# A decoder kernel's first two turns laid out anew: maxima in row strips, a masked bias table, three weight remainders moved

## The chip, the cores and the metric

The kernel runs as one program on one core of a Trainium2 chip. The metric is the device time of one execution in microseconds (us). Three runs of the kernel before took 1294.16, 1295.29 and 1297.60 us; their median is 1295.29 us.

## The reference, cut to what matters

Three blocks follow each other on x of shape (16, 256, 256): 16 batches of 256 rows of 256 columns.

1. Self-attention with 16 heads of 16 columns. Queries and keys are divided by their length, a bias that depends on head and distance is added, only earlier positions count (`causal = pos[None, :] - pos[:, None] < 0`), then softmax, the values, Wo, and a hidden layer of 1024 with relu (W1, W2).
2. Cross-attention with 8 heads of 32 columns against `ctx_1024`, and a hidden layer of 1024 (`ffn_w1`, `ffn_w2`).
3. A choice of one of 8 experts per row by the nearest centroid, and that expert's hidden layer.

```python
bias = rel_bias[bucket]                       # by distance and head
attn = (q @ k + bias) * scale                 # per head
attn = where(causal, attn, -1e6); attn = softmax(attn)
```

The kernel computes exp(score) and multiplies it by a table `eb` = exp(bias − the largest bias that the row can see), which is zero where the position is masked. The table is the same for all 16 batches and is made once, at the beginning.

## The kernel before, in words

The program is written engine by engine, each with its own ordered list of work; the engines meet only at semaphores. Every engine works strictly in its written order, and so does SP, which issues the DMAs: a wait at the head of a list holds all that stands behind it.

**Turns.** The attention blocks run as a software pipeline over `PHASES` (line 138). Stage P takes the statistics of x of one batch, A is self-attention with its hidden layer, B the cross-attention, D the hidden layer behind it, C the routing. Turn 0 runs P alone, turn 1 P and A, turn 2 P, A and B, turn 3 P, A, B and D; turns 4 to 15 run all five. The experts' tiles follow. The change concerns turns 0 to 3.

**The bias table.** TensorE spreads the bias by distance into bank 0; VectorE copies it into `bd` (L1448), SP writes it 16 times to DRAM and reads it back shifted, so that `eb` holds each head's bias by row and column (L645 to L651). The running maximum over distance (`top_rows`, L1456) is spread over all partitions by `spread_tops` (L1616): two products of 128 contracted rows for each of eight rounds, in two banks by turns, and ScalarE copies each round out (`copy_tops`, L718). Four rounds stand ahead of turn 1, four in its middle. VectorE subtracts them from `eb` in four groups of four heads (`subtract_maxima`, L1143), ScalarE takes the exponential of each group (`bias_exp`, L726), and GpSimd sets the masked part to zero with two selections for each group (`mask_bias`, L957).

**Scores of self-attention.** In each turn TensorE makes the scores of a head, ScalarE their exponential (L857), VectorE multiplies by `eb` (L1358), and TensorE multiplies by the values, four heads at a time (`weigh`). `PLAN` (line 77) gives the order that all engines keep: scores of heads 0 to 3, weigh group 0, heads 4 to 11, weigh group 1, and so on. Ahead of the scores TensorE turns queries and keys; VectorE copies the queries out (L1347) and ScalarE the keys (L833).

**The weights' two parts.** From turn 3 on, the weights w11 (stage D), w01 and w02 (stage A) are used as a rounded part and a remainder. Both are made in turn 2, for n = 0, 1, 2 in the order `SPLIT` = w11, w01, w02. ScalarE rounds into a buffer (`round_aside`, L732), SP writes the buffer to DRAM, VectorE overwrites it with the remainder (`low_parts`, L1155), SP writes that too (L683 to L687). There are two buffers, so n = 2 uses that of n = 0 again:

```python
if n == 2:                                    # round_aside, ScalarE, L737
    act.wait_ge(s_low_out[SPLIT[0]], 16)      # remainder of n = 0 is in DRAM
```

In turn 2, ScalarE's `round_aside((2,))` stands at L881, directly ahead of the copy of stage A's turned rows (`A.z`, L885), from which stage A's hidden layer starts. VectorE's `low_parts((0,))` stands ahead of the score plan (L1350), `low_parts((1,))` behind the addition of the attention's output (L1370), `low_parts((2,))` ahead of stage A's last addition (L1418). SP loads the remainder of w11 for use in turn 3 at L697, behind all six writes; TensorE's first product of stage D in turn 3 waits for it (L1759). SP loads the three rounded parts at the beginning of turn 3 (L672).

Of the kernel before, what the change touches and what calls it, by code (L numbers as in the profile page):

```python
# [33 lines left out]


# [35 lines left out]


def b_s(*heads):
    return ("score", "B", heads)

# [6 lines left out]


DRAIN_PLAN = [("lengths", "C", 0)] + [("out", "D", n) for n in range(6)]


def plan_of(turn):
    return DRAIN_PLAN if turn.first == B + 2 else PLAN


def _banks():


# [31 lines left out]

# [13 lines left out]

class Turn:


# [22 lines left out]

# [4 lines left out]


def _build(nc, d, ctx):
# [6 lines left out]

# [4 lines left out]

# [9 lines left out]

# [5 lines left out]

# [25 lines left out]

# [19 lines left out]
    s_exp, s_masked, s_tp2 = sem("bias_exp"), sem("bias_masked"), sem("toeplitz_second_half_read")  # L248
    s_w = sem("weights_scaled")
    s_fold = sem("bias_through_hidden_weights")  # L250

# [46 lines left out]

# [4 lines left out]

# [39 lines left out]


    def doubles(stack, sizes, wanted):

# [24 lines left out]

# [23 lines left out]


# [19 lines left out]

    def flat(ap):
        return ap.rearrange("p a b -> p (a b)")

# [11 lines left out]

# [45 lines left out]


# [47 lines left out]

# [3 lines left out]

# [20 lines left out]

# [30 lines left out]

# [23 lines left out]

    PAIRS = TILES_MAX // 2


# [18 lines left out]

    @block.sync
    def _(sp):
# [7 lines left out]

# [22 lines left out]
        def turn(it):  # L664
            if it.first == B + 1:
                load_experts()
            if it.first == SPLIT_FROM:
                for name in SPLIT:
                    sp.wait_ge(s_low_out[name], 16)
                full(sp, Turn(SPLIT_FROM - 1, 0), "A.out")  # L670
                for name in SPLIT:
                    sp.dma_start(flat(weight_hi[name][:]).bitcast(F32), hi_of[name].ap()).then_inc(s_round[name], 16)  # L672
# [9 lines left out]
            if it.first == SPLIT_FROM - 1:  # L682
                for n, name in enumerate(SPLIT):  # L683
# [3 lines left out]
                    sp.dma_start(low_of[name].ap(), made_low[n % 2].bitcast(F32)).then_inc(s_low_out[name], 16)  # L687
            if "A" in it.stages and it.first >= SPLIT_FROM:
# [17 lines left out]

    @block.scalar
    def _(act):  # L710
# [7 lines left out]
        def copy_tops(rounds):  # L718
            for n in rounds:
                act.wait_ge(s_top_full, n + 1)  # L720
                pair = bias_max[n // 4][:, 2 * (n % 4):2 * (n % 4) + 2]
                copy(pair, bank[TOP_BANKS[n % 2]][:].rearrange("p (h s) -> p h s", s=S)).then_inc(s_top, 1)

        copy_tops(range(4))

        def bias_exp():  # L726
            for q in range(H0 // GROUP):
                act.wait_ge(s_eb, 2 * q + 2)
# [23 lines left out]
        def turn(it):  # L752
# [24 lines left out]
            if A:  # L777
                if it.first == 1:
                    copy_tops(range(4, 8))
# [37 lines left out]
            if A:  # L817
# [3 lines left out]
                if it.first == 1:  # L821
                    bias_exp()
# [8 lines left out]
            for t in range(T):  # L831
                if A:
# [9 lines left out]
            for what, st, n in plan_of(it):  # L842
# [10 lines left out]
                for head in n if what == "score" else ():  # L853
                    ps = full(act, it, f"{st}.s{head}")
# [56 lines left out]

# [21 lines left out]

    @block.gpsimd
    def _(pool):
# [18 lines left out]
        def mask_bias():  # L957


            for q in range(H0 // GROUP):  # L960
                pool.wait_ge(s_exp, q + 1)
                heads = slice(GROUP * q, GROUP * q + GROUP)
                for at in (P, S):
                    part = eb[:, heads, at:at + P]
# [1090 lines left out]
```

## Time and profile before

| What | Value |
|---|---|
| Median of three runs | 1295.29 us |
| Span of the profiled execution | 1292.8 us (its own device time is not listed; the median lies 2.5 us above its span) |
| TensorE busy | 1185.8 us, 92% |
| VectorE busy | 845.0 us, 65% |
| ScalarE busy | 626.6 us, 48% |
| GpSimd busy | 417.6 us, 32% |
| TensorE busy in the second slice of 32 us | 4 tenths, at half the clock |

The span goes from the first to the last instruction. The page cuts it into 40 slices of 32 us; TensorE is at 9 tenths in all slices from the fifth on, save one at the change to the experts. The first four slices (0 to 129 us) are at 5, 4, 8 and 7 tenths; they hold turns 0 to 2.

### The profile page before, as it was taken

What the parts mean: (1) busy time and instruction counts of PE and PEld (TensorE: products, weight loads), DVE (VectorE), ACT (ScalarE), POOL (GpSimd) and SP (SyncE); (2) the same over time, 40 slices, a digit from 0 to 9 for tenths busy, and PEclk for the clock granted to TensorE, in tenths of its full rate; (3) what the DMA queues carried; (4) which work ended last, traced back from release to release, by engine and by line L of the source; (5) the groups of instructions that cost most, each with busy time, mean ns of one, the idle gap of its engine ahead of it and who ended that gap; (6) DMA issues with size and microseconds to landing.
All of it is one profiled execution on the core that took longest, in us unless ns stands there. A gap on an engine that the chain in (4) does not pass through costs nothing.

```text
span 1292.8 us, 29943 instructions
## 1 busy us (share of the span) xinstructions
PE 1185.8 (92%) x9698; PEld 945.4 (73%) x9699; DVE 845.0 (65%) x2166; ACT 626.6 (48%) x1296; POOL 417.6 (32%) x711
## 2 busy tenths in 40 slices
PE   5487999999999999999999999999999726999998
PEld 3274778787777878787877778787877614888886
DVE  4727668677777777786777777776865664333332
ACT  3427355564647474655646474746553541222222
POOL 2310314142322314141423223141502413555554
PEclk9598999999999999999999999999999856999999
DMA  8502530303030321303030312213037401222221
GB/s 267 142 1 115 228 115 17 116 16 114 16 114 28 102 81 49 128 18 114 16 114 16 114 39 90 86 44 130 9 115 271 169 33 37 73 70 77 68 77 46
DMA packets 51769, 112.30 MB, mean 87 GB/s; under 512 B 7333, under 2 KB 38863, under 8 KB 44944
## 3 DMA queue, kind: packets, MB, share of 16 engines
q1 hardware_dynamic: 45456, 96.81, 22.0%
q0 software_dynamic: 5616, 14.43, 3.8%
q10 hardware_dynamic: 656, 0.52, 0.1%
q8 instruction: 25, 0.41, 0.1%
q14 instruction: 16, 0.13, 0.0%
HBM read 89.72 MB, written 22.94 MB: 87 GB/s over the span
## 4 chain that ended last, share of the span: by engine, by line
PE 75%; DVE 12%; ACT 5%; issue 5%; POOL 1%; DMA 1%; SPq 0%; DVEq 0%; ACTq 0%; POOLq 0%
PE bank L1601 68%; PE bank L1636 3%; DVE a_p L1358 2%; PE bank L1802 2%; ACT shared L862 2%; PE bank L1983 1%; ACT a_p L857 1%; DVE up_low L1168 1%; PE bank L1950 1%; DVE b_ql L1258 1%; DVE a_split L1285 1%; DVE a_split L1286 1%; DVE a_split L1284 1%; DVE a_ss L1295 1%; POOL shared L975 1%
## 5 line engine op out<-in xcount | busy, mean ns | idle before, releaser
L1601 PE MATMUL bank<-shared 128*128 128x256 f32 (+4 forms) x1728 | 319.1, 375 | 25.0 <-DVE shared L1528 12.2
L1601 PEld LDWEIGHTS bank<-shared 128*128 128x128 f32 (+2 forms) x1728 | 220.1, 166 | 85.5 <-issue 31.3
L1358 DVE TENSOR_TENSOR a_p<-a_p,eb 128x385 f32<-128x385 f32 x256 | 125.9, 555 | 74.2 <-ACT a_p L857 74.2
L1039 POOL TENSOR_SCALAR a_rz<-a_ms 128x2 f32<-128x2 f32 x16 | 3.1, 192 | 405.5 <-ACT a_sq L889 405.5
L857 ACT ACTIVATE a_p<-bank 128x385 f32<-128x385 f32 x256 | 105.1, 503 | 42.7 <-PE bank L1601 42.6
L1564 DVE TENSOR_TENSOR shared<-bank,shared 128x512 f32<-128x512 f32 x39 | 27.0, 691 | 94.1 <-ACT shared L924 94.1
L862 ACT ACTIVATE shared<-bank 128x512 f32<-128x512 f32 x128 | 66.1, 602 | 36.1 <-PE bank L1601 36.1
L1321 DVE TENSOR_REDUCE shared<-bank 128x2 f32<-128x512 f32 x128 | 79.4, 682 | 1.2 <-PE bank L1601 1.2
L1019 POOL TENSOR_TENSOR a_split<-a_sq,a_split 128x256 f16<-128x256 f32 x64 | 42.8, 700 | 103.0 <-ACT a_split L807 103.0
L1601 PE MATMUL bank<-down,shared 128*128 x312 | 73.7, 379 | 0.8 <-ACT shared L926 0.8
L1601 PEld LDWEIGHTS bank<-down,shared 128*128 128x128 f32 x312 | 59.0, 189 | 10.0 <-issue 1.0
L1601 PE MATMUL bank<-a_p,a_v 128*32 128x256 f32 (+1 forms) x1024 | 58.5, 347 | 7.9 <-DVE a_p L1358 6.2
L924 ACT ACTIVATE shared<-bank 128x512 f32<-128x512 f32 x39 | 23.3, 597 | 85.1 <-PE bank L1601 85.1
L1601 PE MATMUL bank<-w_low,a_hT_hi 128*128 128x256 f32 x224 | 62.9, 281 | 0.0
L1601 PE MATMUL bank<-w_hi,a_hT_low 128*128 128x256 f32 x224 | 62.6, 279 | 0.0
L1601 PE MATMUL bank<-w_hi,a_hT_hi 128*128 128x256 f32 x224 | 62.5, 279 | 0.0
L1091 POOL DMA_INDIRECT out_rows<-shared x39 | 39.5, 1013 | 70.6 <-DVE shared L1574 62.9
L975 POOL TENSOR_TENSOR shared<-shared,mhalf 128x2 f32<-128x2 f32 x80 | 58.1, 726 | 12.7 <-POOL shared L1007 6.6
L1601 PE MATMUL bank<-w0qk,a_xnT 128*128 128x512 f32 x128 | 60.0, 612 | 0.7 <-ACT a_xnT L750 0.7
L1601 PE MATMUL bank<-d_qT_hi,w_hi 128*128 128x256 f32 x256 | 58.1, 309 | 1.8 <-DVE d_qT_low L1179 1.8
L895 ACT ACTIVATE a_hT_hi<-bank 128x512 fp32r<-128x512 f32 x56 | 33.6, 599 | 52.8 <-PE bank L1601 52.8
L1601 PE MATMUL bank<-up_hi,m_xhi 128*128 x156 | 53.0, 421 | 0.3 <-issue 0.3
(251 smaller groups left out, 2928.9 us busy)
## 6 DMA issues: line engine op xcount, KB each, us to landing
w_low<-low_w SPq DMA_DIRECT2D x44, 1024.0 KB, 4.8
up<-in_L_ffn_up_w SPq DMA_DIRECT2D x8, 1024.0 KB, 14.4
x_in<-in_x SPq DMA_DIRECT2D x16, 256.0 KB, 2.7
shared<-in_ctx SPq DMA_DIRECT2D x16, 256.0 KB, 3.0
rows_x<-shared SPq DMA_DIRECT2D x16, 256.0 KB, 5.9
rows_skip<-shared SPq DMA_DIRECT2D x16, 256.0 KB, 6.2
down<-in_L_ffn_down_w SPq DMA_DIRECT2D x8, 512.0 KB, 12.4
toep<-a_hT SPq DMA_DIRECT2D x1, 3072.0 KB, 10.2
```

Source lines behind the costliest of these rows:

```text
L857: nc.scalar.activation(a_p[:, head % NPA], ps[:, 0:SCOLS], ACT.Exp).then_inc(e_sem(f"A.s{head}"), 1)
L862: nc.scalar.activation(b_p[:, head % NPB].rearrange("p t s -> p (t s)"), ps[:], ACT.Exp).then_inc(e_sem(f"B.s{head}"), 1)
L895: nc.scalar.activation(flat(a_hT_hi[:, 2 * n:2 * n + 2]), ps[:], ACT.Relu).then_inc(sig["a_hhi"], 1)
L975: pool.tensor_tensor(out, in_, mhalf[:, 0:out.shape[-1]], ALU.pow).then_inc(sig[name], 1)
L1019: ins = pool.tensor_tensor(a_split[:, t, H0:, slot, :], hat[:, H0:], a_split[:, t, H0:, 0, :], ALU.subtract)
L1091: pool.indirect_dma_start(out=d["out"], out_offset=bass.IndirectOffsetOnAxis(ap=m_token[:, u], axis=0), in_=m_out[:, u], in_offset=None, b ...
L1321: dve.tensor_reduce(b_nm[:, n // 4, :, n % 4, 0:1], ps[:].rearrange("p (m s) -> p m s", s=S), AX_X, ALU.max, negate=True).then_inc(e_sem(f ...
L1358: tt(a_p[:, n_ % NPA], a_p[:, n_ % NPA], eb[:, n_], ALU.mult).then_inc(sig["a_p"], 1)
L1564: tt(m_h[:, u], bank[2 + 2 * u][:], m_sg[:, u], ALU.mult).then_inc(mig[u]["m_h"], 1)
L1601: return mm(out, lhsT=lhsT, rhs=rhs, start=first, stop=last, **kw)
L1636: ins = nc.tensor.transpose(ps[:, c * S + t * P:c * S + (t + 1) * P], x[:, t, c * P:(c + 1) * P], ident[:])
L1802: ins = nc.tensor.transpose(ps[:, g * P:(g + 1) * P], a_split[:, t, h:h + 2].rearrange("p h s d -> p (h s d)"), ident16[:])
```

## The change

- `spread_tops` becomes 16 products of 32 contracted rows, four at a time in the four 32-row strips of the array, into eight banks without a wait between them, all ahead of turn 1. They wait for the centroid norms (banks 1 and 2), and ScalarE's eight copies stand ahead of turn 1 as well. `turn(Turn(0, 0))`, the statistics of batch 0, moves ahead of the small chains and the weight scaling on VectorE.
- `bd` is filled with −1e30 in place of zero and its entry for distance 0 stays so; the exponential then gives zero there, and the eight selections on GpSimd go.
- `subtract_maxima` for groups 0, 1 and 2 is laid between VectorE's query copies; group 3 goes to GpSimd. `bias_exp` is spread: group 0 where all four were, group 1 between the two key copies, group 2 ahead of head 2, group 3 ahead of head 6.
- Turn 1 has a plan of its own with two score groups ahead of the weighing.
- In turn 2 `round_aside((0,))` moves behind the four split copies; `low_parts` 0, 1 and 2 move to the places behind the addition of the attention's output, behind the statistics of x, and to the end of the turn. SP loads the rounded w11 already in turn 2.

```diff
-TOP_BANKS = (3, 7)
+TOP_PAIRS = (0, 2, 4, 6, 1, 3, 5, 7)
+TOP_BANKS = (3, 4, 5, 6, 7, 0, 1, 2)
+MASKED = -1.0e30
+FIRST_PLAN = [a_s(0, 1), a_s(2, 3), a_s(4, 5), a_s(6, 7), ("weigh", "A", 0), a_s(8, 9), a_s(10, 11), ("weigh", "A", 1)]
+FIRST_PLAN += [a_s(12, 13), a_s(14, 15), ("weigh", "A", 2), ("weigh", "A", 3), ("norm", "A", 0), ("norm", "A", 1)]
...
+    def subtract_maxima(eng, q):
+        eng.wait_ge((s_tp, s_tp2)[q // 2], 16 * T)
+        eng.wait_ge(s_top, len(TOP_PAIRS))
...
+        eng.tensor_tensor(eb[:, heads, S:S + P], eb[:, heads, P:S], top[:, :, 0:P], ALU.subtract).then_inc(made, 1)
+        eng.wait_ge(made, before + 1)
+        eng.tensor_tensor(eb[:, heads, 0:S], eb[:, heads, 0:S], top, ALU.subtract).then_inc(made, 1)
...
-                for name in SPLIT:
+                for name in SPLIT[1:]:
                     sp.wait_ge(s_low_out[name], 16)
...
                     sp.dma_start(low_of[name].ap(), made_low[n % 2].bitcast(F32)).then_inc(s_low_out[name], 16)
+                    if n == 0:
+                        sp.dma_start(flat(weight_hi[name][:]).bitcast(F32), hi_of[name].ap()).then_inc(s_round[name], 16)
...
-        copy_tops(range(4))
+        for n, at in enumerate(TOP_PAIRS):
+            act.wait_ge(s_top_full, n + 1)
+            pair = bias_max[at // 4][:, 2 * (at % 4):2 * (at % 4) + 2]
+            copy(pair, bank[TOP_BANKS[n]][:].rearrange("p (h s) -> p h s", s=S)).then_inc(s_top, 1)
...
-            if it.first == SPLIT_FROM - 1:
-                round_aside((0,))
             if A:
                 for t in range(T):
                     taken(act, it, f"A.qk{t}")
...
+            if it.first == SPLIT_FROM - 1:
+                round_aside((0,))
...
+                if it.first == 1 and t == 1:
+                    bias_exp((1,))
...
+                    if it.first == 1 and head in (2, 6):
+                        bias_exp((2 if head == 2 else 3,))
...
+            subtract_maxima(pool, H0 // GROUP - 1)
-                    pool.affine_select(out=part, in_=part, compare_op=ALU.is_gt, fill=0.0, base=0,
-                                       pattern=[[0, GROUP], [1, P]], channel_multiplier=-1).then_inc(s_masked, 1)
...
-            if it.first == 1:
-                subtract_maxima()
             if A:
                 for t in range(T):
+                    if it.first == 1:
+                        subtract_maxima(dve, t)
                     ps = full(dve, it, f"A.q{t}")
...
-            if it.first == SPLIT_FROM - 1:
-                low_parts((0,))
+            if it.first == 1:
+                subtract_maxima(dve, 2)
...
             if it.first == SPLIT_FROM - 1:
-                low_parts((1,))
+                low_parts((0,))
...
+            if it.first == SPLIT_FROM - 1:
+                low_parts((1,))
...
-            if it.first == SPLIT_FROM - 1:
-                low_parts((2,))
...
+            if it.first == SPLIT_FROM - 1:
+                low_parts((2,))
...
-        dve.memset(bd, 0.0).then_inc(s_bd, 1)
+        dve.memset(bd, MASKED).then_inc(s_bd, 1)
+        turn(Turn(0, 0))
...
+        pe.wait_ge(s_cent, 3)
+        for half in range(2):
+            for odd in range(2):
+                for n in range(4):
+                    at = 4 * half + n
+                    h = 2 * TOP_PAIRS[at] + odd
+                    rows = slice(32 * n, 32 * n + 32)
+                    row = ident[rows, COPIES * h:COPIES * h + 1].to_broadcast([32, P])
+                    ins = product(bank[TOP_BANKS[at]][:, odd * S:odd * S + S], row, top_rows[rows])
```

## Rows read from the trace of the kernel before

**Rows 1.** Page: chain that ended last by engine, and one DMA issue.
```profile
PE 75%; DVE 12%; ACT 5%; issue 5%; POOL 1%; DMA 1%; SPq 0%; DVEq 0%; ACTq 0%; POOLq 0%
...
w_low<-low_w SPq DMA_DIRECT2D x44, 1024.0 KB, 4.8
```

**Rows 2.** Chain of waits, 0 to 60 us: start, duration, what.
```profile
17.37 1.10 ACT a_xl L906 x2
...
31.75 1.16 DVE eb L1151
...
42.10 1.48 ACT eb L730
...
45.55 0.49 PE bank L1601 x3
...
56.37 1.97 DVE a_p L1358 x4
```

**Rows 3.** Timeline, all engines, 0 to 130 us: start, duration, instructions, idle before.
```profile
11.14 0.17 DVE L1471 TENSOR_SCALAR shared<-bank 128x8 f32<-128x8 f32 x1 [1.11 <-PE bank L1601]
...
12.66 0.74 DVE L1191 BATCH_NORM_STATS2 a_st<-x_in 128x6 f32<-128x256 f32 x2
13.05 0.59 ACT L722 COPY shared<-bank 128x512 f32<-128x512 f32 x1 [4.46 <-PE bank L1601]
...
14.75 0.59 ACT L722 COPY shared<-bank 128x512 f32<-128x512 f32 x1 [1.12 <-PE bank L1601]
...
19.91 3.70 PE L1601 MATMUL bank<-w0qk,a_xnT 128*128 128x512 f32 x8 [0.67 <-ACT a_xnT L750]
...
36.10 2.28 POOL L965 TENSOR_SCALAR_AFFINE_SELECT eb<-eb 128x512 f32<-128x512 f32 x2 [1.06 <-ACT eb L730]
...
41.99 1.27 DVE L1347 COPY a_qk<-bank 128x1024 f16<-128x1024 f16 x2
...
43.66 1.22 POOL L965 TENSOR_SCALAR_AFFINE_SELECT eb<-eb 128x512 f32<-128x512 f32 x2 [0.34 <-ACT eb L730]
...
51.18 3.18 ACT L857 ACTIVATE a_p<-bank 128x385 f32<-128x385 f32 x8 [3.48 <-PE bank L1601]
```

**Rows 4.** Timeline of GpSimd, 90 to 175 us: an addition of 512 columns.
```profile
135.40 1.27 POOL L1043 TENSOR_TENSOR x_keep<-x_keep,a_xl 128x512 f32<-128x512 f32 x1
```

**Rows 5.** Timeline of VectorE, 108 to 152 us.
```profile
110.22 2.29 DVE L1160 TENSOR_TENSOR made<-shared,made 128x2048 fp32r<-128x2048 f32 x1 [2.22 <-DMA rounded_w<-made]
...
130.97 2.28 DVE L1160 TENSOR_TENSOR a_hT_low<-w,a_hT_low 128x2048 fp32r<-128x2048 f32 x1
...
150.77 0.73 DVE L1199 TENSOR_SCALAR shared<-shared 128x256 f32<-128x256 f32 x2 [1.14 <-POOL shared L975]
```

**Rows 6.** Timeline of TensorE, 100 to 175 us.
```profile
114.54 1.51 PE L1601 MATMUL bank<-a_p,a_v 128*32 128x256 f32 x16 [1.40 <-DVE a_p L1358]
...
154.45 0.49 PE L1601 MATMUL bank<-d_qT_hi,w_hi 128*128 128x256 f32 x2
```

**Rows 7.** Timeline of ScalarE, 110 to 135 us.
```profile
113.14 2.06 ACT L862 ACTIVATE shared<-bank 128x512 f32<-128x512 f32 x4 [2.22 <-PE bank L1601]
...
126.49 1.93 ACT L739 CAST made<-w 128x2048 fp32r<-128x2048 f32 x1
133.00 0.59 ACT L750 COPY a_xnT<-bank 128x512 f32<-128x512 f32 x1 [4.57 <-PE bank L1636]
```

**Rows 8.** DMA issues, 132 to 146 us: last number is us from issue to landing.
```profile
low_w<-a_hT_low SPq DMA_DIRECT2D x1, 1024.0 KB, 3.9
...
w_low<-low_w SPq DMA_DIRECT2D x1, 1024.0 KB, 7.6
```

**Rows 9.** Stretches: length, busy (x) of PE, PEld, DVE, ACT, POOL; clock, DMA.
```profile
62.00:66.00 4.00, 3.78 (x8) 2.52 (x8) 2.15 (x6) 0.00 (x0) 0.00 (x0) 0.50 0.00 0
...
109.00:111.00 2.00, 0.48 (x8) 0.17 (x7) 0.78 (x1) 1.90 (x5) 0.00 (x0) 0.94 0.14 57
111.00:114.00 3.00, 2.08 (x32) 1.82 (x32) 3.00 (x5) 0.86 (x2) 0.00 (x0) 0.50 0.22 90
```

More of the change, by code:

```diff
@@ L81 @@
 PLAN += [("out", "D", 5), ("weigh", "B", 1), ("norm", "A", 0), ("norm", "A", 1), ("norm", "B", 0), ("norm", "B", 1)]
+FIRST_PLAN = [a_s(0, 1), a_s(2, 3), a_s(4, 5), a_s(6, 7), ("weigh", "A", 0), a_s(8, 9), a_s(10, 11), ("weigh", "A", 1)]
+FIRST_PLAN += [a_s(12, 13), a_s(14, 15), ("weigh", "A", 2), ("weigh", "A", 3), ("norm", "A", 0), ("norm", "A", 1)]
 DRAIN_PLAN = [("lengths", "C", 0)] + [("out", "D", n) for n in range(6)]
 def plan_of(turn):
+    if turn.first == 1:
+        return FIRST_PLAN
     return DRAIN_PLAN if turn.first == B + 2 else PLAN
@@ L627, in tile_steps @@
         body(PAIRS, 1, 0, 0)
+    def subtract_maxima(eng, q):
+        eng.wait_ge((s_tp, s_tp2)[q // 2], 16 * T)
+        eng.wait_ge(s_top, len(TOP_PAIRS))
+        heads = slice(GROUP * q, GROUP * q + GROUP)
+        top = bias_max[q // 2][:, GROUP * (q % 2):GROUP * (q % 2) + GROUP]
+        made, before = (s_eb, 2 * q) if q < H0 // GROUP - 1 else (s_eb_last, 0)
+        eng.tensor_tensor(eb[:, heads, S:S + P], eb[:, heads, P:S], top[:, :, 0:P], ALU.subtract).then_inc(made, 1)
+        eng.wait_ge(made, before + 1)
+        eng.tensor_tensor(eb[:, heads, 0:S], eb[:, heads, 0:S], top, ALU.subtract).then_inc(made, 1)
     @block.sync
@@ L716, in _, with bias_exp @@
         nc.scalar.activation(lam[:, 1:2], lam[:, 0:1], ACT.Exp, scale=-1.0).then_inc(s_lam, 1)
[L718 to L722, printed above, removed]
-        copy_tops(range(4))
-        def bias_exp():
-            for q in range(H0 // GROUP):
-                act.wait_ge(s_eb, 2 * q + 2)
+        for n, at in enumerate(TOP_PAIRS):
+            act.wait_ge(s_top_full, n + 1)
+            pair = bias_max[at // 4][:, 2 * (at % 4):2 * (at % 4) + 2]
+            copy(pair, bank[TOP_BANKS[n]][:].rearrange("p (h s) -> p h s", s=S)).then_inc(s_top, 1)
+        def bias_exp(which):
+            for q in which:
+                act.wait_ge(*((s_eb, 2 * q + 2) if q < H0 // GROUP - 1 else (s_eb_last, 2)))
                 part = eb[:, GROUP * q:GROUP * q + GROUP, 0:S + P]
@@ L1447, in _ @@
         dve.wait_ge(s_pe_setup, 1)
-        dve.tensor_copy(bd[:, P:P + S], bank[0][:, 0:S]).then_inc(s_bd, 1)
+        dve.tensor_copy(bd[:, P + 1:P + S], bank[0][:, 1:S]).then_inc(s_bd, 1)
         dve.wait_ge(s_bd, 2)
@@ L1478, in _ @@
         dve.wait_ge(s_const, CONSTS)
-        turn(Turn(0, 0))
         each(dve, turn, skip=1)
@@ L1614, in _ @@
         ins.then_inc(s_pe_setup, 1)
-        def spread_tops(rounds):
-            for n in rounds:
-                if n >= 2:
-                    pe.wait_ge(s_top, n - 1)
-                for h in (2 * n, 2 * n + 1):
-                    row = ident[:, COPIES * h:COPIES * h + 1].to_broadcast([P, P])
-                    ins = product(bank[TOP_BANKS[n % 2]][:, h % 2 * S:h % 2 * S + S], row, top_rows)
-                ins.then_inc(s_top_full, 1)
         pe.wait_ge(s_bmax, 2 + T)
-        spread_tops(range(4))
-        pe.wait_ge(s_w, C)
         pe.wait_ge(s_cent, 3)
+        for half in range(2):
[6 more added lines that the diff above has]
+                    ins = product(bank[TOP_BANKS[at]][:, odd * S:odd * S + S], row, top_rows[rows])
+                    if odd:
+                        ins.then_inc(s_top_full, 1)
+        pe.wait_ge(s_top, len(TOP_PAIRS))
         def transposes(it, job, x):
@@ L1743, in turn @@
             if A:
+                if it.first == 1:
+                    pe.wait_ge(s_w, C)
                 taken(pe, it, "A.xn")
@@ L1768, in turn @@
                 rows_out(it, "A.v", a_xnT, w0v)
-                if it.first == 1:
-                    spread_tops(range(4, 8))
-                    pe.wait_ge(s_top, 8)
             def rough(jobs):
```

25 lines of the change are left out of this document (5 added, 20 removed).

## The prediction

> **What bounds the kernel now.** I read the page first. In its chain that ended last TensorE holds 75% of the span and VectorE 12% [rows 1]. From the fifth slice of 32 us on TensorE is busy throughout, so time can be won or lost in the first 130 us alone, and a delay there moves all that follows by the same amount. The chain of waits over the first 60 us [rows 2] then shows what sets the end of turn 1. At 31.75 us VectorE begins four groups of subtractions; the exponential of the last starts at 42.10, and the first score product only at 45.55. From there to the last multiplication by the table (56.37 + 1.97 = 58.34) there are four rounds of score, exponential, multiplication and weighing, one behind the other. The timelines [rows 3 to 7] give the durations. Turn 2 was read for what each waiting instruction holds back in its engine's order, SP's list included.
>
> **Opening.** The strips start when the centroid norms are ready: 11.14 + 0.17 [rows 3], later by the statistics of batch 0 that now stand ahead on VectorE (0.74 [rows 3], with the two aggregates an estimated 1.0). That makes 12.4 us. In the trace one round of two products took 14.75 − 13.05 = 1.70 us, from copy to copy [rows 3]. If four strips run side by side, the first bank is full one such round later, at 14.1. ScalarE's eight copies follow. Four evictions of 512 columns took 2.06 us [rows 7], so eight take 4.1, and `a_xl` starts at 18.2 and not at 17.37 [rows 2]: **+0.8**. The norms that `a_xl` also needs come earlier than before, so the copies decide. Bounds: 0 if a round takes half as long, as at the full clock; +5.0 if strips run one after another (eight rounds, an estimated three at 1.70 and five at half that, end at 21.8, the last copy at 22.4). I take the middle one, the round as it was measured.
>
> The gap that this leaves on TensorE (about 15.9 to 19.4) may cost `A.qk` the full clock. These eight instructions took 3.70 us [rows 3]; at half speed for that long 1.8 us more. From 109 to 111 us TensorE was busy for 0.48 us at 0.94, from 111 to 114 it was granted 0.50 [rows 9]; whether the clock is up by 16 us in the new order is not shown. Bounds 0 and +1.8; I take **+0.9**. The four rounds that leave the middle of turn 1 I cost at nothing: there they lay beside VectorE's chain of inverse lengths, for which ScalarE has to wait anyway. Were that cover not there, the four evictions' 2.1 us [rows 7] could be won.
>
> **Turn 1.** Before, 31.75 to 45.55 is 13.8 us. A group took (42.10 − 31.75)/4 = 2.6. After: two groups and one query copy of 0.64 [rows 3] reach 37.6; the exponential of group 1 takes 1.48 [rows 2], 39.1; the second key copy some 0.95 (two of them fill 43.58 to 45.55 [rows 2]), 40.1; the first score at 40.25: −5.3. From there ScalarE sets the pace: 16 exponentials at 3.18/8 = 0.40 [rows 3], two table groups at 1.48, half a microsecond to the first one and some 1.4 of waiting for slots that the weighing frees, 11.3; the last multiplication ends half a microsecond later. So 11.8 against 12.8: −1.0 more, together −6.2.
>
> Against it stands group 3 on GpSimd. An addition of 512 columns takes it 1.27 us [rows 4]; 1024 columns are estimated at twice that, 2.5. Two selections took 2.28 us beside VectorE's subtractions and 1.22 when VectorE copied from PSUM [rows 3]: the two engines take turns at something. GpSimd comes free at about 35.1, just when VectorE starts group 1, and these two instructions can hold group 1 and 2 back by 0 to 2.9 us on the path. I take 1.7, since who comes first is open: **−4.5**, between −6.2 and −3.3. By the Trainium skill (page "SBUF — State Buffer", section "Who interferes with whom") a VectorE instruction with two SBUF inputs and a GpSimd instruction that reads SBUF exclude each other for the whole instruction. The selections' two durations agree; by the rule alone the term is −3.3 if GpSimd comes first and about −5.3 if VectorE does. The masking that goes costs nothing either way: the selections were behind VectorE's own subtractions.
>
> **Turn 2, scores.** `low_parts((0,))` waited for its DMA and ran 110.22 to 112.51 ahead of the table multiplications; weighing of group 0 began at 114.54, 1.40 us after TensorE was free [rows 5, 6]. ScalarE's first exponential of the B scores at 113.14 [rows 7] shows when those were done. With the multiplications in time, weighing starts there: **−1.4**, between 0 (what follows is held elsewhere) and −3.0 (the half clock of 111 to 114 [rows 9] ends sooner too). Moving `round_aside((0,))` behind the split copies brings nothing: ScalarE has the same work to do before the key copies, which come as late as before.
>
> **Turn 2, the wait that replaces it.** `round_aside((2,))` on ScalarE still waits until the remainder of w11 is in DRAM, and `A.z`'s copy stands right behind it. That remainder is now made where w01's was: 130.97 to 133.25 [rows 5]. Its DMA was 3.9 us from issue to landing from this place [rows 8]: 137.2. Then the rounding, 1.93 [rows 7], and `A.z` starts at 139.1 in place of 133.00 [rows 7]: **+6.1**. TensorE's hidden layer of stage A waits for it and nothing else is left to it in that turn, so no cover. Bounds 5.6 (rounding and copy overlapping) and 6.8 (two more megabyte transfers are issued right behind). TensorE stands still for over 6 us; between 62 and 66 us it ran dense products at 0.50 for 4.0 us [rows 9], which gives away 2 us. I take **+1.6**, bounds 0 and 2.
>
> **Turn 3, first product of stage D.** `low_parts((2,))` is now VectorE's last work in turn 2, behind `b_xl` (150.77 + 0.73 = 151.50, +2.29 = 153.8 [rows 5]). SP writes that remainder, and only behind it issues the load of w11's remainder, about 154.2. It landed 7.6 us after issue in the same pairing [rows 8]; 161.8 against D's first product at 154.45 [rows 6], 7.3 late. As the old load shared its last microseconds with three more, I take **+6.8**; 4.5 if it is as quick as the median of all such loads, 4.8 us [rows 1]; 7.3 at most. VectorE's own delay of 2.29 at that place lies beneath this wait. Half clock once more: **+1.6**, bounds 0 and 2. That rounded w11 comes earlier brings nothing, since D's first product did not wait for it.
>
> **Sum.** 0.8 + 0.9 − 4.5 − 1.4 + 6.1 + 1.6 + 6.8 + 1.6 = +11.9. On the profiled span of 1292.8 that is 1304.7. The median of the runs lies 2.5 above that span, so I expect **1307.0 us**.
>
> **The rivals.**
> - *The remainder of w11 is back in time* (only the first wait shows). For it: such loads do land in 4.8 us elsewhere. Against: issue alone comes at 154.2, 0.2 before it is needed. 1307.0 − 6.8 − 1.6 = 1298.6.
> - *Neither round trip reaches the path; faster.* Place: ScalarE's wait ahead of `A.z`. It decides at the moment when the remainder lands: were that before 131, `A.z` would still follow the turned rows at 133.00. Then 1298.6 − 6.1 − 1.6 = 1290.9. Against it: the remainder is computed only from 130.97 on.
> - *The clock does not fall* in the three gaps: 1307.0 − 0.9 − 3.2 = 1302.9. For it: 0.94 was still granted from 109 to 111 us. Against: 62 to 66 us.
> - *The strips do not run side by side*: the opening costs 5.0 in place of 0.8, 1311.2. No row shows full-precision products in row strips.
>
> **How the numbers follow.** What a measurement of this kernel can tell from no change is about 0.3%, 3.9 us: 1291.4 to 1299.2. My forecast with its own spread in turn 1 has 58%, the steady clock 13%, the strips in a row 10%, the first wait alone 10%, neither wait 6%; 3% is left for both gains and losses that I have not seen. Faster: the neither-case and a little, 7%. Within: most of the first-wait case, 9%. Slower: 84%. The low ends of all terms sum to +0.9, the high ends to +21.7; all at once is unlikely, so the range goes from the first-wait case, 1298, to the strips' case with a slow load, 1313.
>
> **What would show it.** In the trace after: `A.z`'s copy on ScalarE released by a rounding that itself waited about 9 us or more for a DMA; TensorE idle some 6 us there, with 0.50 behind it; a second idle stretch of 5 to 7 us ahead of D's first product in turn 3, released by the load of the remainder; the first score about 4 us earlier in the chain and the last multiplication of turn 1 likewise; strips' products in four banks overlapping; GpSimd's two subtractions well above 3.8 us together. The prediction is wrong if either of the two idle stretches is missing, or if turn 1 wins more than 7 us.

## The result: 1315 us, 1.4% slower

The changed kernel took a median of 1315.05 us (1311.9 to 1316.16), the kernel before, beside it on the same chip, 1296.44 us (1294.16 to 1298.52). The ratio is 1.0138, with a 95% interval of 1.0119 to 1.0158. The forecast was 1307.0 us with a range of 1298 to 1313: the sign came as predicted, the time lies 2.05 us above the range, and the loss is 18.6 us where 11.9 were expected.

The page of the profiled execution after, with the span, the chain that ended last, for [rows 1], and one group of instructions:

```profile
span 1314.1 us, 29937 instructions
...
PE 74%; DVE 12%; ACT 5%; issue 5%; DMA 2%; POOL 1%; DVEq 0%; SPq 0%; ACTq 0%; POOLq 0%
...
L1521 PE MATMUL bank<-d_qT_hi,w_hi 128*128 128x256 f32 x256 | 58.5, 311 | 8.1 <-DMA w_low<-low_w 6.6
```

The span grew from 1292.8 to 1314.1. The chain as a whole hardly changed (DMA went from 1 to 2%), and the last row alone names a culprit: stage D's products, which had to wait 6.6 us for the load of the remainder. The rest has to be read from the timeline. Its columns are start, duration, engine, line, operation and count, and in brackets the idle time before it with its releaser; L581 and L583 are the two instructions of `subtract_maxima`, L678 `bias_exp`, L687 `round_aside`:

```profile
12.56 3.79 PE L1521 MATMUL bank<-a_hT,ident 32*128 32x256 f32 x32 [0.35 <-DVE shared L1396]
...
14.63 4.01 ACT L672 COPY shared<-bank 128x512 f32<-128x512 f32 x8 [5.93 <-PE bank L1521]
...
18.45 1.16 ACT L855 ACTIVATE a_xl<-x_in,a_sc 128x256 f32<-128x256 f32 x2
...
19.75 1.09 PE L1554 MATMUL bank<-ident,a_xl 128*128 128x128 f32 x4 [3.40 <-ACT a_xl L855]
...
21.61 5.43 PE L1521 MATMUL bank<-w0qk,a_xnT 128*128 128x512 f32 x8 [0.77 <-ACT a_xnT L698]
...
35.09 1.15 DVE L581 TENSOR_TENSOR eb<-eb,shared 128x512 f32<-128x512 f32 x1
...
38.35 1.18 POOL L581 TENSOR_TENSOR eb<-eb,shared 128x512 f32<-128x512 f32 x1
38.38 1.70 DVE L581 TENSOR_TENSOR eb<-eb,shared 128x512 f32<-128x512 f32 x1
...
39.61 2.50 POOL L583 TENSOR_TENSOR eb<-eb,shared 128x1024 f32<-128x1024 f32 x1
40.11 3.08 DVE L583 TENSOR_TENSOR eb<-eb,shared 128x1024 f32<-128x1024 f32 x1
...
43.71 0.68 DVE L581 TENSOR_TENSOR eb<-eb,shared 128x512 f32<-128x512 f32 x1
...
44.42 1.22 DVE L583 TENSOR_TENSOR eb<-eb,shared 128x1024 f32<-128x1024 f32 x1
...
45.75 0.83 PE L1521 MATMUL bank<-a_qk 64*128 64x256 f16 x8 [6.27 <-ACT a_qk L698]
...
67.82 9.69 PE L1521 MATMUL bank<-a_xnT,w 128*128 128x256 f32 x32 [0.68 <-ACT a_xnT L698]
...
116.27 1.51 PE L1521 MATMUL bank<-a_p,a_v 128*32 128x256 f32 x16
...
135.97 0.34 SPq L639 DMA_DIRECT2D low_w<-made  x1
...
140.87 1.90 ACT L687 CAST made<-w 128x2048 fp32r<-128x2048 f32 x1 [11.56 <-DMA low_w<-made]
142.67 0.58 ACT L698 COPY a_xnT<-bank 128x512 f32<-128x512 f32 x1
...
143.30 9.50 PE L1521 MATMUL bank<-a_xnT,w 128*128 128x256 f32 x32 [7.65 <-ACT a_xnT L698]
...
173.27 0.76 PE L1521 MATMUL bank<-d_qT_hi,w_hi 128*128 128x256 f32 x2 [6.59 <-DMA w_low<-low_w]
```

For the row at 67.82 the kernel before has the first of these two lines; the second is its granted clock at that time, with the columns of the table further below:

```profile
67.97 7.17 PE L1601 MATMUL bank<-a_xnT,w 128*128 128x256 f32 x32 [0.68 <-ACT a_xnT L750]
...
66.00:68.00 2.00, 0.69 (x5) 0.45 (x5) 1.46 (x5) 0.67 (x2) 0.00 (x0) 0.91 0.00 0
```

Read beside [rows 2 to 7], the delay against the kernel before builds up as follows: `a_xl` 1.1 us late; the first subtraction 3.3; the first score 0.2 (45.75 against 45.55); the hidden layer of turn 1 takes 9.69 us in place of 7.17, and at the beginning of turn 2 the delay is 3.2; `A.z`'s copy 9.7 late (142.67 against 133.00), behind a rounding that itself waited 11.56 us for a DMA; stage D's first product 18.8 late (173.27 against 154.45). At the last copy ahead of the scores of turn 3 it is 21.3, and it stays there to the end.

The same table of stretches as [rows 9] (length, busy time of PE, PEld, DVE, ACT, POOL with counts, then the granted clock, DMA share and GB/s), from after:

```profile
56.00:58.00 2.00, 0.68 (x20) 0.28 (x12) 2.00 (x5) 0.80 (x3) 0.00 (x0) 1.00 0.01 4
...
60.00:62.00 2.00, 0.54 (x1) 0.50 (x2) 1.90 (x6) 0.00 (x0) 0.00 (x0) 0.50 0.00 0
...
72.00:74.00 2.00, 2.00 (x9) 1.69 (x8) 0.00 (x0) 0.23 (x1) 1.59 (x6) 0.76 0.01 4
...
136.00:142.00 6.00, 0.00 (x0) 0.00 (x0) 2.37 (x9) 1.13 (x1) 0.00 (x0) 0.65 0.93 281
142.00:146.00 4.00, 2.70 (x6) 2.18 (x7) 0.00 (x0) 2.05 (x6) 1.77 (x3) 0.50 0.92 346
...
166.00:173.00 7.00, 0.68 (x6) 0.37 (x4) 5.89 (x20) 1.07 (x2) 0.00 (x0) 0.92 0.94 339
173.00:176.00 3.00, 2.73 (x13) 2.76 (x14) 0.00 (x0) 0.00 (x0) 0.00 (x0) 0.50 1.03 434
```

The clock's 1.00 is 2.4 GHz and 0.50 is 1.2 GHz. TensorE does nothing from 136 to 142 and next to nothing from 166 to 173, and each time it resumes at 0.50. In turn 1 the clock is up at 56 to 58, during the last weighings, and lost again by 60 to 62, where TensorE waits 2.81 us for VectorE's normalisation; from there to 72.9 us the output projection and the first 5 us of the hidden layer run at 0.50. In the kernel before the clock comes up once, at 66.4 us, ahead of the hidden layer.

### The profile page after: what moved, and what is told of

It reads as the page before. It is cut to its first block, busy times and chain, and to the rows that moved or that the text cites. A ratio compares the mean times of both kernels' runs of the same rounds, so it can differ in the third digit from the quotient of the medians.

```text
span 1314.1 us, 29937 instructions
## 1 busy us (share of the span) xinstructions
PE 1191.6 (91%) x9698; PEld 948.8 (72%) x9699; DVE 844.4 (64%) x2164; ACT 624.8 (48%) x1296; POOL 412.8 (31%) x705
## 4 chain that ended last, share of the span: by engine, by line
PE 74%; DVE 12%; ACT 5%; issue 5%; DMA 2%; POOL 1%; DVEq 0%; SPq 0%; ACTq 0%; POOLq 0%
PE bank L1521 67%; PE bank L1554 3%; PE bank L1717 2%; DVE a_p L1279 2%; ACT shared L811 2%; PE bank L1896 1%; ACT a_p L806 1%; DVE up_low L1091 1%; PE bank L1863 1%; DVE a_split L1207 1%; DVE a_split L1206 1%; DVE a_ss L1216 1%; DVE a_split L1205 1%; DVE b_ql L1180 1%; POOL shared L915 1%
## 5 line engine op out<-in xcount | busy, mean ns | idle before, releaser
L734 ACT ACTIVATE shared<-bank,shared 128x256 f32<-128x256 f32 x64 | 30.3, 473 | 50.8 <-PE bank L1521 50.8
## 6 DMA issues: line engine op xcount, KB each, us to landing
toep<-a_hT SPq DMA_DIRECT2D x1, 3072.0 KB, 10.3
```

The costliest lines, as they stand in the source:

```text
L734: nc.scalar.activation(b_hT[:, 2 * n], ps[:, 0:S], ACT.Relu, bias=b11[:, 2 * n:2 * n + 1])
```

## Experiments

All of them do the whole computation. "After" is the changed kernel; each median is given with that of the kernel before on the same chip. The runs used several chips, and the median of the kernel before lay between 1296.19 and 1298.16 us on them, so a difference between two runs on different chips is good to about 2 us only.

### Which half of the change costs what

**first_turns_only**: after, with the roundings, remainders and loads of turns 2 and 3 put back where they were.

```diff
+            if it.first == SPLIT_FROM - 1:
+                low_parts((0,))
             for what, st, n in plan_of(it):
...
             if it.first == SPLIT_FROM - 1:
-                low_parts((0,))
+                low_parts((1,))
             if Bb:
                 ps = full(dve, it, "B.wo")
...
+            if it.first == SPLIT_FROM - 1:
+                low_parts((2,))
             if A:
                 ps = full(dve, it, "A.out")
```

> The changed kernel with the weights' remainders made where they were before (turns 2 and 3 as before). Theory: the two DMA round trips cost 18.1 us of the profile's 21.3 and go with it; what is left is what stood at the scores of turn 2 in the profile after, 3.2 us late, so the time is about 1299.5 us (1296.4 + 3.2). Rival, the recorded sum: turns 0 and 1 win 2.8 us, so 1293.6.

1298.96 us against 1296.19; ratio 1.0017 (1.0005 to 1.0029). The new opening and turn 1 do not win anything: 2.8 us are lost, where the recorded sum has 0.8 + 0.9 − 4.5 = −2.8. The profiled execution, one of the two quickest (1295.32), has the hidden layer of turn 1 at the full clock and starts it 0.7 us earlier than before (67.27 against 67.97). Turn 2 takes even this back:

```profile
114.52 1.51 PE L1519 MATMUL bank<-a_p,a_v 128*32 128x256 f32 x16 [1.99 <-DVE a_p L1279]
...
155.82 0.48 PE L1519 MATMUL bank<-d_qT_hi,w_hi 128*128 128x256 f32 x2
```

The first weighing starts when it did before (114.52 against 114.54 [rows 6]), since VectorE's remainder ahead of it waits for a DMA that lands no earlier (110.20 against 110.22 [rows 5]). Behind it the granted clock comes back at 120.5 us, in the kernel before at 117.6, and stage D's first product is 1.4 us late (155.82 against 154.45).

**remainders_only**: the kernel before, with nothing but those moves (the diff shows the first two of the remainders).

```diff
-            if it.first == SPLIT_FROM - 1:
-                low_parts((0,))
             for what, st, n in plan_of(it):
...
             if it.first == SPLIT_FROM - 1:
-                low_parts((1,))
+                low_parts((0,))
             if Bb:
                 ps = full(dve, it, "B.wo")
```

> The kernel before with the weights' remainders moved and nothing else. Theory: both waits with the half clock behind them, 18 us, so about 1314.5 us. Rival: the loss needs the new first turns as well (it comes from both together), then clearly less, under 1308.

1316.06 us, ratio 1.014 (1.0112 to 1.0169): the whole loss. So the slowdown lies in the moved remainders. The two halves alone lose 19.9 and 2.8 us, together 22.6 and so 4.0 more than the whole change; they share a price, and the 5.6 us by which the first turns alone miss the sum (2.8 lost where 2.8 were to be won) can't be added to the rest. This profile too has the clock rise and fall ahead of turn 1's hidden layer, which takes 9.78 us. The timeline shows both waits as in after:

```profile
143.37 1.90 ACT L741 CAST made<-w 128x2048 fp32r<-128x2048 f32 x1 [11.55 <-DMA low_w<-made]
...
175.82 0.77 PE L1603 MATMUL bank<-d_qT_hi,w_hi 128*128 128x256 f32 x2 [6.61 <-DMA w_low<-low_w]
```

### The two waits, taken away one at a time

**rounding_behind**: after, with ScalarE's third rounding behind the copies of stage A's hidden layer, so that `A.z` no longer stands behind it.

```diff
-            if it.first == SPLIT_FROM - 1:
-                round_aside((2,))
...
                         nc.scalar.activation(dst, ps[:], ACT.Relu).then_inc(e_sem(f"A.h{n}"), 1)
+            if it.first == SPLIT_FROM - 1:
+                round_aside((2,))
```

> The changed kernel with ScalarE's third rounding moved behind the copies of stage A's hidden layer in turn 2, so that A.z's copy no longer waits for the DMA. Theory: 7.0 us of wait and 2.3 of half clock go, the second wait grows by about 1.3 as the last remainder is made later against the rest: about 1307 us. Rival: something else holds A.z's copy, then the time stays near 1315.

1308.93 us, ratio 1.0093 (1.0068 to 1.0119), 6.1 us below after. Its timeline:

```profile
135.62 0.59 ACT L698 COPY a_xnT<-bank 128x512 f32<-128x512 f32 x1 [6.38 <-PE bank L1554]
...
136.25 7.17 PE L1521 MATMUL bank<-a_xnT,w 128*128 128x256 f32 x32 [0.68 <-ACT a_xnT L698]
...
165.74 0.77 PE L1521 MATMUL bank<-d_qT_hi,w_hi 128*128 128x256 f32 x2 [8.43 <-DMA w_low<-low_w]
```

`A.z` is now released by TensorE's turned rows at 135.62, 7.05 us earlier than in after, and the 32 products behind it take 7.17 us: wait and half clock are gone together. Of these 9.4 us the second wait takes 1.9 back: it grew from 6.59 to 8.43.

**load_ahead**: after, with SP's load of w11's remainder within the list of writes, behind those of n = 1.

```diff
+                    if n == 1:
+                        after(sp, "b_p_used", it.batch("B"))
+                        sp.wait_ge(s_low_out["w11"], 16)
+                        sp.dma_start(flat(w11_low[:]).bitcast(F32), low_of["w11"].ap())
```

> The changed kernel with SP's load of w11's remainder issued ahead of the last remainder's two writes. Theory: the wait of 6.8 us ahead of stage D's first product and 2.6 of half clock behind it go, some 0.5 to 1 come back because VectorE's chain behind the last remainder is no longer covered: about 1306.5 us. Rival: the product waits for the last remainder on VectorE in any case, then over 1311.

1308.36 us, ratio 1.0093 (1.0067 to 1.0118), 6.7 below after. Stage D's first product waits for nothing that the trace shows, and is short again (0.48 against 0.76). This execution is the quickest of its four (1304.51) and has turn 1's hidden layer at 7.17 us:

```profile
162.60 0.48 PE L1524 MATMUL bank<-d_qT_hi,w_hi 128*128 128x256 f32 x2
```

**both_waits_gone**: the two diffs above together.

> The changed kernel with both edits at once: third rounding behind stage A's hidden layer, load of w11's remainder ahead of the last remainder's writes. Theory: both waits go; the last remainder now waits for its own rounded part's DMA and holds VectorE's work for stage D's first product by some 3 us, so about 1300 us. Rival: the two waits overlap in part, then not below 1304.

1304.54 us, ratio 1.0048 (1.0031 to 1.0064). The theory missed by 4.5: 10.5 us went, not 6.1 + 6.7 = 12.8, and not what first_turns_only leaves. The trace names what came in their place:

```profile
146.65 0.91 SPq L637 DMA_DIRECT2D rounded_w<-made  x1
...
157.03 2.29 DVE L1086 TENSOR_TENSOR made<-w,made 128x2048 fp32r<-128x2048 f32 x1 [6.57 <-DMA rounded_w<-made]
159.24 0.68 DVE L1104 TENSOR_TENSOR d_qT_low<-bank,d_qT_hi 128x512 fp32r<-128x512 f32 x1
...
160.03 0.77 PE L1524 MATMUL bank<-d_qT_hi,w_hi 128*128 128x256 f32 x2 [6.37 <-DVE d_qT_low L1104]
```

ScalarE ended the third rounding at 142.19, but its write is issued only at 146.65: in SP's list it stands behind the write of the second remainder and the load, which go out at 145.81 and 146.23, when VectorE has made that remainder. In load_ahead the write went out at the same time, 146.56; there VectorE came to it only at 159.58. So TensorE's work moved forward and the transfers did not. VectorE's third remainder waits 6.57 us for that write, and the low half of stage D's rows stands behind it in VectorE's list. TensorE waits 6.37 us in the same place as before, released by another engine.

**third_wait_gone**: both_waits_gone, with that third remainder moved into turn 3.

```diff
-            if it.first == SPLIT_FROM - 1:
-                low_parts((2,))
...
             if A:
                 heads(1)
+            if it.first == SPLIT_FROM:
+                low_parts((2,))
```

> both_waits_gone with VectorE's last remainder (n = 2) moved from the end of turn 2 to turn 3, behind the two multiplications of the heads; the whole computation. Theory: in both_waits_gone that remainder waited 6.6 us for the round trip of the third rounding and held the low half of stage D's turned rows behind it, so stage D's first product came 6.4 us late and at half the clock, together 8; without it 1304.5 - 8 = 1296.5, at most 1298 if VectorE's 2.3 us now show ahead of the scores. Rival (the transfers of this stretch are what is late, not VectorE's order: the load of the remainder, 8.3 us from issue to landing, holds D's first product next): 1302 or above.

1302.0 us against 1298.16; ratio 1.0031 (1.0018 to 1.0045). This is 2.5 us better and not 8. It lies at the number of the rival, but only 1.24 us of it is the rival's reason, a wait for the load. (The profiled execution took 1297.77 and is the quickest of ten, the next took 1300.52; that of both_waits_gone took 1301.99.)

```profile
154.50 0.48 PE L1524 MATMUL bank<-d_qT_hi,w_hi 128*128 128x256 f32 x2 [1.24 <-DMA w_low<-low_w]
...
159.75 2.69 DVE L1086 TENSOR_TENSOR made<-w,made 128x2048 fp32r<-128x2048 f32 x1
...
162.37 3.67 DVE L1247 TENSOR_REDUCE shared<-bank 128x2 f32<-128x512 f32 x6
...
163.79 0.50 PE L1524 MATMUL bank<-b_kh,b_qh 32*128 32x256 f32 x4 [1.81 <-DVE shared L1247]
...
164.67 0.63 PE L1524 MATMUL bank<-d_qT_hi,w_low 128*128 128x256 f32 x2
```

D's first product is back at 154.50 with 1.24 us of waiting. But the 2.69 us of the remainder now stand ahead of the reductions that free the banks of the next scores; TensorE waits 1.81 us there, and its next products take 0.63 in place of 0.40, at the half clock once more. In each of the places tried, such a remainder has something behind it, in some engine's list, that TensorE waits for.

### The first turns

**group3_on_vector**: first_turns_only, with group 3's subtraction on VectorE.

```diff
-            subtract_maxima(pool, H0 // GROUP - 1)
...
             if it.first == 1:
                 subtract_maxima(dve, 2)
+                subtract_maxima(dve, 3)
```

> The kernel of the run first_turns_only with the fourth group's subtraction on VectorE behind the third in place of GpSimd. Theory: on GpSimd it held VectorE's second group for 2.6 us, so the first score comes 2.6 us earlier; VectorE pays 1.9 to 2.3 ahead of its multiplications, so the time is 0.3 to 1.5 below 1299.0. Rival: GpSimd's group cost the path nothing, then 1 to 2 us slower, 1300 to 1301.

1291.52 us against 1297.85; ratio 0.995 (0.9933 to 0.9968): 7.4 us below first_turns_only, where 1.5 at most were expected.

```profile
38.23 0.67 DVE L581 TENSOR_TENSOR eb<-eb,shared 128x512 f32<-128x512 f32 x1
38.94 1.23 DVE L583 TENSOR_TENSOR eb<-eb,shared 128x1024 f32<-128x1024 f32 x1
...
42.72 0.83 PE L1519 MATMUL bank<-a_qk 64*128 64x256 f16 x8 [3.40 <-ACT a_qk L696]
```

Without GpSimd beside them, group 1's two subtractions take 0.67 + 1.23 in place of 1.70 + 3.08. That is 2.9 us, all on the path: the first score starts at 42.72, in first_turns_only at 45.66 and in after at 45.75. The two profiled executions are 3.3 us apart (1291.99 and 1295.32). The other 4.1 of the medians lie between executions of one kernel: those of first_turns_only fall into two groups some 4 us apart, two in the quick one and eight in the other; of the six here five lie from 1289.7 to 1292.0 and one at 1295.7. The runs below, which add products, bear on these groups; why more executions are quick here is not shown.

**first_turns_busy**: first_turns_only, with products on TensorE whose results nobody reads, put where it stood still: eight behind the strips, four and six behind the third and fourth weighing of turn 1.

```diff
+        def keep_busy(n, b):
+            for _ in range(n):
+                product(bank[b][:, 0:P], ident[:], ones[:])
...
+        pe.wait_ge(s_top, 1)
+        for _ in range(8):
+            product(bank[TOP_BANKS[0]][:, 0:P], ident[:], ones[:])
         pe.wait_ge(s_top, len(TOP_PAIRS))
...
+                    if it.first == 1 and n >= 2:
+                        taken(pe, it, "A.qk1")
+                        keep_busy(4 if n == 2 else 6, 5)
```

> The kernel of the run first_turns_only with products that nobody reads on TensorE where it stood still: 8 of 128 columns behind the strips, 4 behind the third and 6 behind the fourth weighing of turn 1. Theory: what the new first turns win is given back by the half clock at A.qk (2.2 us) and at the attention's output and hidden layer of turn 1 (1.9, and 2.5 more in executions where the clock comes back late); with TensorE kept busy about 1293.5 us against 1299.0. Rival: the clock has nothing to do with it and the extra products only add, 1299 to 1300.

1290.49 us (1289.66 to 1290.87), ratio 0.9938 (0.9923 to 0.9953): 8.5 below first_turns_only, and 3 more than the theory. Added work makes the kernel faster. Ahead of the hidden layer the output projection takes 1.99 us, in after 3.78. Its stretches:

```profile
54.00:56.00 2.00, 2.00 (x29) 1.41 (x25) 1.97 (x5) 0.31 (x1) 0.00 (x0) 0.93 0.01 4
56.00:58.00 2.00, 1.94 (x24) 1.54 (x16) 1.87 (x5) 0.00 (x0) 0.00 (x0) 1.00 0.03 8
...
60.00:62.00 2.00, 1.22 (x7) 0.76 (x6) 1.94 (x6) 0.00 (x0) 0.00 (x0) 1.00 0.00 0
```

The same stretches of first_turns_only, whose profiled execution took 1295.32 us:

```profile
56.00:58.00 2.00, 1.11 (x16) 0.40 (x12) 2.00 (x5) 0.71 (x2) 0.00 (x0) 0.50 0.01 4
...
64.00:66.00 2.00, 1.22 (x4) 0.41 (x4) 0.81 (x2) 0.00 (x0) 0.00 (x0) 0.54 0.00 0
66.00:68.00 2.00, 1.33 (x7) 1.03 (x8) 0.76 (x4) 1.37 (x5) 0.00 (x0) 1.00 0.00 0
```

So there are three courses. In first_turns_busy the clock rises at 54 us and stays up beyond the hidden layer. In after it rises at 56, falls in the gap at 59, and is back at 73. In this execution of first_turns_only it does not rise ahead of the gap at all, and is up at 66, some 7 us before after's. Up to there after and first_turns_only hold the same instructions, so the course can differ between executions of the same work. A rise just ahead of the gap was worse here than none.

**before_busy**: the kernel before, with the same products behind the third and fourth weighing (the first and the last part of the diff above).

> The kernel before with the same unread products behind the third and fourth weighing of turn 1 (4 and 6), nothing else. Theory: the attention's output runs at the full clock (1.9 us) and the hidden layer always does; about 1293 us. Rival: no change, 1296.2.

1295.69 us, ratio 0.9981 (0.9969 to 0.9992). 2.2 us, where 3.2 were expected (1296.2 to 1293). In the profiled execution the clock is up from 61.4 us, and the output projection takes 1.99 us for the 3.78 of before, the 1.8 of the theory; the hidden layer took 7.17 in before already. This execution lost time elsewhere: its first subtraction starts at 34.30, that of before at 31.75 [rows 2]. The list of clock changes in its trace shows the clock at half from 20.5 to 23.9 us, and the eight products of `A.qk` take 5.08 us for 3.70. So the opening of the kernel before too differs between executions.

**busy_opening** and **busy_weighing** are first_turns_busy with only the eight products of the opening (the diff's middle part), and only the ten behind the weighings (its last part).

> first_turns_only with only the eight unread products behind the strips; the whole computation. Theory: the eight products of A.qk go from 5.43 to 3.67 us and the transposes ahead of them from 1.09 to 0.63, 2.1 us on the path, and the later half clock stays as it was: 1299.0 - 2.1 = 1296.9. Rival (the gap in the opening costs nothing on the path, the gain of first_turns_busy lay in the weighing alone): 1299.0.

> first_turns_only with only the ten unread products behind the third and fourth weighing of turn 1; the whole computation. Theory: of the 8.5 us of first_turns_busy the opening had 2.1, so 6.4 stay here: 1299.0 - 6.4 = 1292.6. Rival (as in before_busy, where the same products gave 2.2 against a before of 1297.9): 1297.

1292.4 us (ratio 0.9974, 0.9959 to 0.9988) and 1293.17 us (0.9968, 0.9957 to 0.998). The second is as expected; the first is 4.5 better. Alone they give 6.6 and 5.8 us, together 8.5, so they share something. The single times of busy_opening hint at what: seven of twelve lie from 1291.2 to 1292.7, five from 1295.8 to 1297.3, nothing between. Those of first_turns_only lie at 1295.3 (two) and 1298.0 to 1300.7 (eight). The middle of the quick group moved by 3.4 us and that of the other by 2.7, somewhat more than the expected 2.1; the median moved further, because more executions lie in the quick group, though twelve and ten are few to count by. Read with the three courses above, the groups would be executions in which the clock rises ahead of the gap and is lost, and executions in which it does not: in each profile with an early, lost rise (after, rounding_behind, remainders_only) the 32 products of turn 1's hidden layer take 9.65 to 9.78 us, in each without one (before, first_turns_only, load_ahead, both_waits_gone, third_wait_gone, group3_on_vector, busy_opening) 7.17. Of these seven, the six kernels other than before each have a quick group, and the profiled execution is in it. This is argued and not shown, as no kernel has a profile of both groups. What decides between them within one kernel was not found. With the products behind the weighings the two groups lie closer, 1292.7 to 1293.3 and 1294.6 to 1295.0.

**busy_and_vector**: the diffs of first_turns_busy and group3_on_vector together.

> first_turns_busy with group 3's subtraction on VectorE in place of GpSimd; the whole computation. Theory (collision and half clock are two separate prices): beside first_turns_busy's 1290.5 the first score comes 2.9 us earlier, as in group3_on_vector (45.6 to 42.7), and nothing else changes: 1287.6. Rival 1 (both earlier gains, 8.5 and 7.4 us, came from the same thing, the clock of turn 1's hidden layer): 1290. Rival 2 (they add up in full): 1283.

1287.95 us (1287.28 to 1288.56) against 1296.68; ratio 0.9924 (0.9907 to 0.9942). This is the theory's figure to 0.4 us: the collision is worth about 2.5 us by itself once the clock is held. (The medians come from two chips; in the traces the first score is 2.8 us earlier, 40.77 against 43.54, and the hidden layer 2.6, 60.44 against 63.07.) It beats both kernels, by 8.7 us and by 27; of the 8.7, the unread products alone gave the kernel before 2.2. The change as it was made thus held a good half and a bad one, and the good half was hidden by two prices of its own.

## Why the prediction came out as it did

The steps of the sum against the two profiles, in us (a delay is positive):

| Step | Forecast | Measured |
|---|---|---|
| Opening, `a_xl` | +0.8 | +1.1 |
| `A.qk` at half clock | +0.9 | +2.2 |
| Turn 1, first subtraction to last multiplication | −4.5 | −4.0 |
| Clock behind turn 1's weighings | no term | +3.8 |
| Scores of turn 2 | −1.4 | −0.5 |
| Wait ahead of `A.z` | +6.1 | +7.0 |
| Half clock behind it | +1.6 | +2.3 |
| Wait ahead of D's first product | +6.8 | +6.8 |
| Half clock behind it | +1.6 | +2.6 |
| Sum | +11.9 | +21.3 |

Of the 21.3 between the two profiled executions 18.6 are left between the medians: in a later run an execution of the kernel before with this same span of 1292.8 took 1294.50, 1.9 below its median of 1296.44, and after's 1314.1 lies, with the same 1.7 around the span, 0.8 above its own median. The recorded sum took the whole 2.5 as time around the span. Three of its figures are off in the last place: 1295.29 + 11.9 is 1307.2 and not 1307.0, −5.3 − 1.0 is −6.3 and not −6.2, and the high ends of the terms add up to 21.6 and not 21.7. The measured 21.3 nearly reaches that upper end, as four terms exceeded their own upper bounds: 2.2 over 1.8, 7.0 over 6.8, and 2.3 and 2.6 over 2.

**What was right.** Both replaced waits stand where they were predicted, with the predicted releasers, and the second has the predicted size: 173.27 against 154.45 is 18.8, of which 12.0 had come before. The strips run side by side (32 instructions in 3.79 us, 12.56 on), so that rival fell; ScalarE's eight copies took 4.01 us for the 4.1 of the sum. The scores came 10.7 us after the first subtraction in place of 13.8. Of the signs named for the trace, two did not come: the first score is 0.2 us late and the last multiplication 0.6 early, not both about 4 early, and GpSimd's two subtractions took 3.7 us together and not well above 3.8, as it was VectorE that was held.

**What failed first: the clock in turn 1.** The sum follows turn 1 to the last multiplication, which in after ends at 57.73 and before at 58.34, 0.6 early, and takes everything behind it as moved unchanged. But the clock behind it was not the same: in after it rose, fell in the gap and came back at 72.9, in the profile before it came once, at 66.4. No term stands for it, and it is 3.8 us, more than all that the first turns were to win: 0.5 in the transposes ahead of the hidden layer (1.12 for 0.66), 2.5 in the hidden layer, and the rest mostly in 32 products of one column behind it (4.68 for 3.63), which the clock's next fall, at 86.6 us in after and at 86.9 in before, now hit. The old turn 1 has this course too (remainders_only shows it), so this is in part luck: the one profile from which the prediction was worked out is of an execution without it. The median of first_turns_only, 2.8 above before where the sum has 2.8 below, fits a new turn 1 that falls into it more often or more dearly; how often is not shown. Some of the 2.8 is not this course, as the quick execution of first_turns_only loses its lead in turn 2. The new first turns came out ahead only where the clock was held (first_turns_busy, busy_opening, busy_weighing) or the collision was gone (group3_on_vector).

**Second: the opening.** The +0.9 was the middle of 0 and 1.8. It was more than the upper end: eight products took 5.43 us for 3.70, and the transposes ahead of them 1.09 for 0.63. The prediction had seen the gap (3.40 us in the trace), and left open whether the clock is up by 16 us in the new order. The list of clock changes in the traces begins with a rise to 1.00, at 15.2 us in before and at 25.2 in after: ahead of it the same four transposes take as long as at a granted 0.50 later on (1.09 at 19.75, 1.12 at 89.19). So the clock did not fall in this gap, it had not yet come up. With eight products in the gap the rise stands at 16.8 us (first_turns_busy) and 18.4 (busy_opening), and the products of `A.qk` take 3.67 us again.

**Third: the size of the collision.** The term was 1.7, "between 0 and 2.9". VectorE lost 1.70 − 0.68 and 3.08 − 1.22, together 2.9, the upper bound; the alone durations are in the rows at 43.71 and 44.42 above. GpSimd took 1.18 and 2.50 and so lost nothing on the 1.27 and 2.5 of the sum. By the Trainium skill ("SBUF — State Buffer", section "Who interferes with whom") the engine that issues first holds the shared pair for the whole instruction and the other is blocked; the trace agrees nearly: both times GpSimd starts first, and VectorE ends 0.55 and 1.08 us after GpSimd has (40.08 against 39.53, 43.19 against 42.11), which is most of its own 0.68 and 1.22, though 0.13 and 0.14 less. The bound recorded for this case, −3.3 in turn 1, became −4.0: the other steps ahead of the first score went 0.7 better than in the sum, and the scores themselves gave 0.8 and not 1.0.

**Fourth: the terms of the clock behind the waits.** 1.6 each; measured 2.3 and 2.6. The nearest row was a stretch of 4.0 us at 0.50, which costs 2.0, and the sum went below it. The hidden layer behind `A.z` took 9.50 for 7.17.

**Fifth, small ones.** The wait for the remainder was 7.0 and not 6.1: the DMA took 4.87 us (135.97 to 140.84), not the 3.9 of [rows 8]; two more large transfers were issued behind it at once, the mishap that the upper bound 6.8 was for. The 1.4 of turn 2 did come (the weighing starts at 116.27, with 3.2 us of delay before it, so 1.5 earlier than with the old order), but 0.9 of it was gone by the end of the scores: the next products, earlier now, still ran at 0.50.

## What to carry to other kernels

Moving an instruction in one engine's list is priced by what stands behind it there, and a 1 MB write to DRAM that somebody waits for took 3.9 us from issue to landing here at best and 10.3 with others beside it: take one such wait away, and look at once which engine's list holds the next consumer. Where TensorE's work is moved around, give the clock a line of its own in the sum for every gap, also behind the last step of the moved stretch. And two engines that hold each other up are not two engines: the group moved to the idle GpSimd held VectorE back by 2.9 us, where the same group in VectorE's own list took 1.9 (0.68 + 1.23 in group3_on_vector).

## What the runs showed of the hardware that was not expected

Products whose results nobody reads made the kernel 8.5 us faster (1290.49 for 1298.96; by the ratios to the kernel before on each chip, 0.9938 for 1.0017). Executions of one kernel, unchanged, fall into two groups some 4 us apart; that this is whether the clock rises and falls once more ahead of a single hidden layer, which then takes 9.7 us and not 7.17, fits every profile here and is not shown within one kernel. In the first 30 us the granted clock column reads 1.00 in the four traces read there (before, after, first_turns_only, first_turns_busy), also while the eight products of `A.qk` take 5.43 us (after) and 5.25 (first_turns_only) in place of 3.70. The column reads 1.00 wherever the trace has no record of the clock, and the first record stands at 25.2 us in after; ahead of it the durations had to be read.
